# Four-layer graph network: both middle passages in batches of five tiles, and one scratch clear moved

## The diff under test

Passage 1 (layers 1 to 2): the collects of `betas` and of layer 1's sums are issued without waits between, with a semaphore for each batch; each batch of `xn` is updated, normed, staged, multiplied and stored by itself. ScalarE (ACT) takes a share of the copies out of PSUM. Passage 2 (layers 2 to 3): likewise, with layer 2's node network and layer 3's row products interleaved on PE for each batch. Biases `b_self`, `bias_rel`, `be1`, `b_l`, `b_r` become a 65th row of the weights against a row of ones. The reduction over the 8 relations becomes three additions by halves. `put3` is cleared after each group load of layer 2's gather. The layer norm has two whole-array steps merged. The one-hot comparisons read their ladder 0..127 from PSUM bank 7 and no longer from SBUF.

```diff
@@ SyncE @@
             def spill1a(g, s, use):
                 sp.wait_ge(got[s], use * 16 * K + 16 * K)
-                sp.dma_start(group_rows(spill1, g), g1[:, s, :, :]).then_inc(kept["1a"][s], 16)
-                clear_columns(sp, put3, g * K, K, 2, zero3_out)
+                sp.dma_start(group_rows(spill1, g), g1[:, s, :, :]).then_inc(kept[s], 16)
...
-            quads(sp, lambda g, s, uses: load_group("2", put2, z2, filled2, summed2, g, s, uses))
+            def load2(g, s, uses):
+                load_group("2", put2, z2, filled2, summed2, g, s, uses)
+                clear_columns(sp, put3, g * K, K, 2, zero3_out)
+            quads(sp, load2)
@@ GpSimd @@
+            def collect_batches(table, index, rows, landed):
+
+                for i in range(NT):
+                    pool.indirect_dma_start(out=rows[:, i, :], out_offset=None, in_=table[:, :],
+                                            in_offset=bass.IndirectOffsetOnAxis(ap=index[:, i:i + 1], axis=0)).then_inc(landed[i // NB], 16)
...
-            collect(1, betas, eidx, beta_n, before=0)
-            ready((agg_in, 16 * NT))
-            collect(1, state1, eidx, agg)
+            collect_batches(betas, eidx, beta_n, loops_in)
+            collect_batches(state1, eidx, agg, arrived)
...
-            collect(2, state2, eidx, agg2, before=2 * NT)
+            collect_batches(state2, eidx, agg2, ends_in2)
@@ ScalarE @@
-            deviation(2)
-            lift_only(3)
+            def ends2(b):
+                act.wait_ge(mixed, 15 + b + 1)
+                act.wait_ge(tab_out, b * 16 + 16 * (1 + 1 * NBATCH))
+                halves = bank(1).rearrange("p (j c) -> p j c", c=2 * HID)
+                act.activation(bn_rows[:, bass.ds(b * NB + 2, 2), :], halves[:, :, HID:2 * HID], ACT.Copy)
+                act.activation(tb2[:, 2:4, 0:HID], halves[:, :, 0:HID], ACT.Copy).then_inc(rows_up, 1)
+            for b in range(NBATCH):
+                deviation_of(2 + b, b)
+                if b:
+                    ends2(b - 1)
+                lift(3, b)
+            ends2(NBATCH - 1)
...
+            lift2(0)
+            hidden2(0)
+            for b in range(NBATCH):
+                if b < NBATCH - 1:
+                    lift2(b + 1)
+                deviation_of(7 + b, b)
+                if b < NBATCH - 1:
+                    hidden2(b + 1)
+                need(act, mixed_a, 10 + NB * b)
+                lift_turned(place(5, b), hT_c)
+                rows3_of(b)
@@ TensorE @@
-            batches_ahead(pe, turn2, mlp2, finish=out2)
...
-            products(5, lambda b: mix(5, b, wlr_full..., wla_full...))
+            def mix3(b):
+                turn_from(place(5, b), hst_c)
+                pe.wait_ge(lifted, place(5, b) + 1)
+                for j in range(NB):
+                    pe.matmul(bank(3)[:, NB * D + j * 2 * H:NB * D + (j + 1) * 2 * H], lhsT=hT_c[:, j, :],
+                              rhs=wla_full[:, :, :].rearrange("d a h -> d (a h)"), start=True, stop=True)
+                for j in range(NB):
+                    if j in (0, 4):
+                        pe.wait_ge(rows_up, NBATCH + 2 * b + (j == 4))
+                    if j in (1, 3):
+                        pe.wait_ge(taken_a, 10 + 3 * b + (j == 3))
+                    pe.matmul(bank(j % 3), lhsT=hT_c[:, j, :], rhs=wlr_full[:, :, :].rearrange("d a f -> d (a f)"), start=True, stop=True).then_inc(mixed_a, 1)
+            turn2(0)
+            mlp2(0)
+            for b in range(NBATCH):
+                out2(b)
+                if b < NBATCH - 1:
+                    turn2(b + 1)
+                    mlp2(b + 1)
+                mix3(b)
@@ VectorE @@
+            def norm_batch(use, b):
+
+                at = bass.ds(b * NB, NB)
+                col = [lnv[:, k, at] for k in range(4)]
+                step(dve.tensor_reduce(col[0], xn[:, at, :], AX.X, ALU.add))
+                step(dve.scalar_tensor_tensor(out=hn[:, at, :], in0=spread(col[0].unsqueeze(2), P, NB, D), scalar=-1.0 / D, in1=xn[:, at, :],
+                                              op0=ALU.mult, op1=ALU.add))
+                step(dve.tensor_tensor(agg[:, at, :], hn[:, at, :], hn[:, at, :], ALU.mult))
+                step(dve.tensor_reduce(col[1], agg[:, at, :], AX.X, ALU.add))
+                dve.sem_inc(root_in, 1)
+                dve.wait_ge(root_out, use + 1)
+                step(dve.reciprocal(col[3], col[2]))
+                step(dve.scalar_tensor_tensor(out=hn[:, at, :], in0=hn[:, at, :], scalar=0.0, in1=spread(col[3].unsqueeze(2), P, NB, D),
+                                              op0=ALU.max, op1=ALU.mult))
...
+            ladder = bank(7)[:, 0:P]
+            step(dve.tensor_copy(ladder, iota_row[:, 0:P]))
...
-                    dve.tensor_tensor(hots[:, h * K:h * K + K, :], spread(iota_row[:, 0:width].unsqueeze(1), P, K, width),
+                    dve.tensor_tensor(hots[:, h * K:h * K + K, :], spread(ladder[:, 0:width].unsqueeze(1), P, K, width),
...
-                    beats1n.done(dve.tensor_reduce(red1[:, lo:hi, :], prod1[:, lo:hi, :, :].rearrange("p j r c -> p j c r"), AX.X, ALU.add))
+                    for rows in (4, 2):
+                        beats1n.done(dve.tensor_tensor(prod1[:, lo:hi, 0:rows, :], prod1[:, lo:hi, 0:rows, :], prod1[:, lo:hi, rows:2 * rows, :], ALU.add))
+                    beats1n.done(dve.tensor_tensor(red1[:, lo:hi, :], prod1[:, lo:hi, 0, :], prod1[:, lo:hi, 1, :], ALU.add))
...
-            norm_relu(2)
+            def arrive1(b):
+
+                at = bass.ds(b * NB, NB)
+                dve.wait_ge(arrived[b], 16 * NB)
+                step(dve.tensor_tensor(xn[:, at, :], xn[:, at, :], agg[:, at, :], ALU.add))
+                norm_batch(2 + b, b)
+                stage(3, b, hn)
...
+            arrive1(0)
+            for b in range(NBATCH):
+                if b < NBATCH - 1:
+                    arrive1(b + 1)
+                nodes2(b)
...
-            batches_ahead(dve, stage2, nodes2b, early=True)
-            norm_relu(3)
-            node_phase(5, hn, nodes3)
+            stage2(0)
+            stage2(1)
+            for b in range(NBATCH):
+                nodes2b(b)
+                norm_batch(7 + b, b)
+                if b:
+                    dve.wait_ge(turned, place(5, b - 1) + 1)
+                dve.tensor_scalar(hst_c[:, :, :], hn[:, bass.ds(b * NB, NB), :], 1.0, None, ALU.mult).then_inc(staged, 1)
+                if b + 2 < NBATCH:
+                    stage2(b + 2)
+                nodes3(b)
```

More of the change, by code:

```diff
@@ L355, in gnn_program @@
         loaded = [sem(f"loaded{s}") for s in range(4)]
-        rows_in = {n: [sem(f"rows_in{n}_{h}") for h in range(w)] for n, w in (("2", 4), ("3a", 4))}
         got = [sem(f"got{s}") for s in range(4)]
-        kept = {n: [sem(f"kept{n}_{h}") for h in range(w)] for n, w in (("1a", 4), ("3a", 4))}
+        kept = [sem(f"kept{s}") for s in range(4)]
         states_out = [sem(f"states_out{s}") for s in range(4)]
@@ L364, in gnn_program @@
         agg_in = sem("agg_in")
+        loops_in, arrived = ([sem(f"{name}{b}") for b in range(NBATCH)] for name in ("loops_in", "arrived"))
+        rows_up = sem("rows_up")
+        ends_in2 = [sem(f"ends_in2_{b}") for b in range(NBATCH)]
         result_out = sem("result_out")
@@ L377, in gnn_program @@
         BACKWARD = (1, 3, 7, 9)
-        node_vec = {n: sem(f"node_vec{n}") for n in range(1, 7)}
+        node_vec = {n: sem(f"node_vec{n}") for n in (1, 2, 3, 4, 6)}
         norm_in, norm_out = sem("norm_in"), sem("norm_out")
@@ L433, in parts, with place @@
         def parts(s):
-            return ((0, 3, mixed_a, taken_a, {1: 0, 2: 5, 5: 10}[s]), (3, NB, mixed, taken, 5 * s))
+            return ((0, 3, mixed_a, taken_a, {1: 0, 2: 5}[s]), (3, NB, mixed, taken, 5 * s))
+        ENDS2 = [(4, 0), (4, 1), (5, 0), (4, 2), (5, 1), (4, 3), (5, 2), (4, 4), (5, 3), (5, 4)]
+        DVE3, ACT3 = (0, 2, 4), (1, 3)
+        def place(s, b):
+            return 20 + ENDS2.index((s, b))
         def batches_ahead(engine, prepare, body, early=False, finish=None):
@@ L579, in table2 @@
                 sp.wait_ge(taken, 15 + b + 1)
+                sp.wait_ge(rows_up, b + 1)
                 sp.sem_inc(turns, 1)
                 sp.dma_start(tab2.rearrange(by_node, i=NT)[:, bass.ds(b * NB, NB), :], tb2).then_inc(tab_out, 16)
-            batches(sp, table2)
+            for b in range(NBATCH):
+                table2(b)
             sp.dma_start(rows2.rearrange(by_node, i=NT), bn_rows).then_inc(rows_out, 16)
@@ L595, in load_group @@
                         sp.wait_ge(work3, (g - 4) * STEPS3 + READS3)
[L596 to L597 removed]
+                sp.dma_start(rows[:, s, :, :], group_rows(put_rows, g)).then_inc(loaded[s], 16)
+            def load2(g, s, uses):
+                load_group("2", put2, z2, filled2, summed2, g, s, uses)
+                clear_columns(sp, put3, g * K, K, 2, zero3_out)
+            quads(sp, load2)
             def table3(b):
[L601 removed]
```

(117 more changed lines are left out.)

108 lines of the change are left out of this document (46 added, 62 removed).

## The program it belongs to

```python
h = maximum(_layernorm(x), 0)                      # each layer
# layer 1, for each of 8 relations r:
alpha = w / denom[dst]
out += segment_sum(alpha[:, None] * (h @ W[r])[src], dst) + bias[r]
x = x + h @ W_self + b_self + out
# layer 2
h = maximum(_layernorm(x), 0)
m = sigmoid(relu(concat([h[src], h[dst]]) @ We1 + be1) @ We2 + be2) * h[src]
messages = concat([segment_max(m, dst), segment_sum(m, dst)])
x = x + relu(concat([messages, h]) @ Wn1 + bn1) @ Wn2 + bn2 + h
# layer 3
h = maximum(_layernorm(x), 0)
xl, xr = h @ W_l + b_l, h @ W_r + b_r              # 4 heads of 64
score = einsum(leaky_relu(xl[src] + xr[dst]), att) # softmax over the edges of dst, sum, feed-forward
```

## Baseline

| what | value |
|---|---|
| the profiled execution's own time / its span | 5238.84 us / 5236.9 us |
| busy: POOL, DVE, PE, ACT | 68%, 75%, 54%, 15% of the span |
| chain that ended last | POOL 43%, issue 20%, PE 16%, DVE 11%, DMA 7% |
| layer 1's collects: first issue, later issues | 2326.81 us, then one each 1.25 us |
| layer 1's collect of `betas`: idle after every five | 2.10 to 2.25 us |
| layer 2's collect: first issue, idle after every five | 3489.31 us, 2.36 to 2.48 us |
| DVE in passage 1, one batch of `nodes1b` | 11.8 us from L1862 to L1862, of that 6.0 us to the end of L1868, 2.73 us for the first L1866 |
| DVE ops of the layer norm, 128x1600 (five of them, and L1872) | 1.82 us each; L1487 0.99 us |
| DVE ops on 128x320 | 0.33 to 0.49 us |
| passage 2: first `nodes2b` on DVE (L1977), last one | 3508.61 us, 3541.07 us |
| passage 2: layer norm after it, to the first staging | 3542.12 to 3553.86 us |
| passage 2: PE for five tiles of layer 3's rows, 128x512 | 4.54 us when quick, 6.94 us in the first batch |
| L1536, DVE, in 480 to 680 us | 189 instructions, 140.3 us |
| POOL in 1310 to 1441 us, DVE busy all the time with L1700, which reads PSUM | 106 DMAs |
| DMA queues: MB moved in all | 1041.74 MB; `put3`'s clear is 98 x 1040 KB of it |

### Profiler output for the unedited kernel

The page is one execution under the profiler, slowest core; times in us unless marked ns, Lnnn a source line. Parts: engine busy times, 40 slices in busy tenths (PEclk is TensorE's granted clock), DMA queues, the critical chain, the costliest instruction groups (busy, mean ns, idle before and its releaser), DMA issues.

```text
span 5236.9 us, 62187 instructions
## 1 busy us (share of the span) xinstructions
PE 2819.4 (54%) x10695; PEld 1383.4 (26%) x10695; DVE 3951.2 (75%) x10482; ACT 777.7 (15%) x1979; POOL 3567.1 (68%) x3644
## 2 busy tenths in 40 slices
PE   5844277326675000014555555555777777738993
PEld 4522122104665000012222222222333333313332
DVE  8866999436999986655777777744888888889993
ACT  0000032110000025530222222210000000003331
POOL 4777777753777877755777777754777777725552
PEclk9999987657999555556777777667999999969996
DMA  9320266313444368852556656635999999938990
GB/s 348 139 89 9 76 228 225 126 63 123 165 159 159 122 234 301 298 182 88 182 179 183 181 180 179 182 96 204 307 309 313 308 311 308 311 123 285 332 324 21
DMA packets 458404, 1041.74 MB, mean 199 GB/s; under 512 B 129581, under 2 KB 247829, under 8 KB 427884
## 3 DMA queue, kind: packets, MB, share of 16 engines
q1 hardware_dynamic: 167018, 580.42, 30.8%
q0 software_dynamic: 131968, 217.09, 15.0%
q10 hardware_dynamic: 159234, 242.47, 13.3%
HBM read 560.07 MB, written 477.20 MB: 198 GB/s over the span
## 4 chain that ended last, share of the span: by engine, by line
POOL 43%; issue 20%; PE 16%; DVE 11%; DMA 7%; ACT 1%; DVEq 1%; POOLq 0%; ACTq 0%; SPq 0%
POOL arena L674 25%; POOL weights L707 16%; PE psum L1232 5%; PE psum L1233 4%; DMA arena<-tab,ring 4%; PE psum L1283 3%; DVE arena L2086 1%; DVE arena L1574 1%; DVE arena L1833 1%; PE psum L1066 1%; POOL agg L694 1%; DVE arena L2015 1%; POOL arena L694 1%; ACT arena L962 1%; DVE arena L1921 1%
## 5 line engine op out<-in xcount | busy, mean ns | idle before, releaser
L674 POOL DMA_INDIRECT arena<-tab,ring x2352 | 2313.4, 984 | 717.4 <-issue 697.0
L1232 PE MATMUL psum<-arena,ident 128*128 128x512 f32 x1176 | 791.3, 762 | 720.9 <-DMA arena<-tab,ring 537.2
L1574 DVE SCALAR_TENSOR_TENSOR arena<-arena,ns 128x64 f32<-128x64 f32 (+2 forms) x2351 | 870.1, 370 | 274.4 <-issue 74.8
L707 POOL DMA_INDIRECT weights<-arena x784 | 832.1, 1061 | 293.0 <-issue 238.7
L1233 PE MATMUL psum<-arena,ident 128*128 128x512 f32 x1176 | 723.0, 702 | 0.0
L1232 PEld LDWEIGHTS psum<-arena,ident 128*128 128x128 f32 x1176 | 265.0, 241 | 1142.7 <-issue 606.3
L777 POOL TENSOR_TENSOR arena<-arena,score 128x256 f32<-128x256 f32 x294 | 230.6, 809 | 256.8 <-issue 123.0
L1283 PE MATMUL psum<-arena,ident 128*128 128x512 f32 x784 | 362.8, 609 | 63.9 <-DVE arena L2086 63.8
L2015 DVE SCALAR_TENSOR_TENSOR arena<-psum,rowb 128x1024 f32<-128x1024 f32 x196 | 239.1, 1220 | 197.6 <-PE psum L1233 196.9
L1233 PEld LDWEIGHTS psum<-arena,ident 128*128 128x128 f32 x1176 | 271.7, 231 | 382.5 <-issue 382.5
L1154 PE MATMUL psum<-arena 64*128 64x400 f32 x512 | 159.4, 709 | 273.1 <-DVE arena L1633 265.1
(11 more groups left out here) (388 smaller groups left out, 4152.3 us busy)
## 6 DMA issues: line engine op xcount, KB each, us to landing
put<-zero SPq DMA_DIRECT2D x98, 1040.0 KB
arena<-put SPq DMA_DIRECT2D x98, 1040.0 KB, 7.5
spill<-arena ACTq DMA_DIRECT2D x98, 1024.0 KB, 5.4
arena<-spill SPq DMA_DIRECT2D x98, 1024.0 KB
state<-arena ACTq DMA_DIRECT2D x147, 512.0 KB, 3.6
weights<-zero SPq DMA_DIRECT2D x32, 1600.0 KB, 18.3
arena<-weights SPq DMA_DIRECT2D x32, 1600.0 KB, 7.5
put<-zero SPq DMA_DIRECT2D x14, 3584.0 KB
```

The source lines that it names most:

```text
L674: pool.indirect_dma_start(out=rows[:, h, k, :], out_offset=None, in_=table[:, :], in_offset=bass.IndirectOffsetOnAxis(ap=ring[:, h, word + ...
L707: pool.indirect_dma_start(out=weights0[:, :], out_offset=bass.IndirectOffsetOnAxis(ap=words0[:, g, k:k + 1], axis=0), in_=words0f[:, g, K ...
L1232: pe.matmul(place, lhsT=ident[:, :], rhs=rows_of[0][:, s, columns, 0:width], start=True, stop=False)
L1574: beats.add(dve.scalar_tensor_tensor(out=rows[:, s, k, :], in0=before, scalar=mark(ns, g, k), in1=rows[:, s, k, :], op0=ALU.mult, op1=ALU. ...
```

## Measured

New time over old: 0.9865, so faster.

The changed kernel takes 5164.31 us (median of four runs, 5160.24 to 5167.42), against 5234.65 us before on the same chip: 70 us less. The ratio is 0.9865, with a 95% interval of 0.9848 to 0.9882. The forecast was 5177 us, in a range of 5152 to 5200.

The account below looks back on a forecast made before the run. The prediction took the chain to run through GpSimd's waits for VectorE and TensorE in both passages, and through layer 0's scatter-adds. 25 + 14 + 18 + 1 = 58 us off 5235 gave 5177 us, range 5152 to 5200.

Parts of the forecast that it names:

- Passage 1: Between layers 1 and 2: shorter VectorE batches and collects without waits end the puts near 2429 instead of 2455, 25 us saved.
- Passage 2: Between layers 2 and 3: earlier collects and no separate layer norm end it at 3590 against 3603, 14 us saved.
- The one-hot stage: Layer 0's scatter-adds, to 1142 us: comparisons reading the ladder from PSUM no longer slow GpSimd, about 18 us over 155 us.
- five waits of 2.2 us: Between collects before layer 2: without them, 50 collects at 1.25 us from 2327 end at 2389.
- five chained batches: Between layers 2 and 3: each runs norm to node output in about 15 us; five from 3509 reach 3584.
- The moved clear: Layer 2's gather goes to some 0.87 DMA share, costing 3 us at most; layer 1 gets 3 us back.
- The rival by which a saturated DMA: Layer 2's gather: the clear saturates the DMA engines, costing 100 us, giving 5277 us; chance of any slower result 0.03.
- less layer-norm work before layer 1: Before layer 1: a shorter layer norm saves 1 us.

## Review

### Why the prediction was right, and which terms were off

The main cause of the 70 us is twofold. Some 35 us come from the two passages (22.6 and 12.7 in the traces), and about 26 us from a line of the change that has nothing to do with them: the one-hot comparisons during layer 0 read one operand from PSUM. Undoing that line alone brought the last scatter-add from 1113.8 to 1140.3 us; making it alone in the kernel before took 25.6 us off its time. The changed kernel without that line took 5196.6 us, 40 us less than before, and 40 and 26 add to 66 of the 70. Which part of the passages earned what is shown for one part only, the sum over relations; the rest is read from traces.

**The one-hot stage: mechanism right, size too small.** While GpSimd scatter-adds for layer 0, VectorE compares each edge's node number with a row 0..127. The forecast said that scatter-adds beside VectorE's SBUF comparisons come at 1.43 us each instead of 1.25, over 155 us, and gave this 18 us. The traces show 1.198 us busy against 0.958, each with 0.30 us of idle time behind it: 1.50 against 1.26 us. The 1.43 was 40 us divided by the 28 issues seen in that stretch, where an instruction at either edge is counted whole; the mean duration of the group, with the idle time behind it, was the number to take. The length was not short: the comparisons last 147 us (474.1 to 621.3 us). The stage was worth 26 us. The last scatter-add came 28.9 us sooner in all, of which 2.3 us stayed when that row was read from SBUF again. The Trainium skill, in "SBUF — State Buffer", section "Who interferes with whom", says that a VectorE instruction with two SBUF inputs contends with a GpSimd instruction that reads SBUF, and that one with at most one SBUF input, outside the two-port modes, does not. The traces agree in this. The same section calls the shared ports an exclusive lock, and infers that tensor_tensor does not hold up the making of DMA descriptors. These comparisons are tensor_tensor, and GpSimd's indirect DMAs beside them do take longer, so here the measurement decides. Blocking for the whole of an instruction is not seen either: VectorE is busy for 119.5 of 120 us, and GpSimd loses 0.24 us on an issue.

**Passage 1: 25 us forecast, 22.6 measured.** The forecast named five waits of 2.2 us between collects first, as if their going were a gain of 11 us. Its end time goes by VectorE, though: five batches of relation sums, then 12 us to the first rows, then 25 puts. This path held and the credit to the waits did not. With those five waits put back the kernel took 5164.73 us, no more than without, and passage 1 grew by 1.3 us. The trace of the kernel before (timelines of VectorE and GpSimd) could have told:

```profile
2395.54 0.29 DVE L1868 TENSOR_TENSOR xn<-xn,arena 128x128 f32<-128x128 f32 x1
2399.86 1.83 DVE L1872 TENSOR_TENSOR xn<-xn,agg 128x1600 f32<-128x1600 f32 x1 [4.03 <-DMA agg<-state,eidx]
...
2423.10 1.00 POOL L663 DMA_INDIRECT put<-arena,zidx  x1 [24.78 <-DVE arena L1886]
```

After the last relation sum VectorE stood idle for 4.03 us, until the last collect had landed. So the waits alone cost that kernel some 4 us at most and not 11: an estimate from the row, as no run takes them out alone.

The changed kernel:

```profile
2354.24 0.49 DVE L1995 TENSOR_TENSOR xn<-xn,agg 128x320 f32<-128x320 f32 x1
...
2367.55 1.00 POOL L681 DMA_INDIRECT put<-arena,zidx  x1 [9.19 <-DVE arena L2011]
```

The first put comes 23 us sooner after the first collect, from three pieces. VectorE's five batches of relation sums take 51.6 us in place of 61.1 (10.5 in place of 11.8 us for one in the middle). Its idle 4.0 us are gone. And from its first addition of layer 1's sums to the first put it needs 13.3 us with batches, where 23.2 us went by with the layer norm over 1600 columns in steps of 1.82 us. Of the first piece a run shows about half: with the relation sums as one tensor_reduce again, passage 1 grew by 4.9 us. The last piece is read from the traces and no run undoes it alone. The puts were forecast to end 102 us after the first collect; the last was issued at 104.0. (The forecast's own two times for this passage, 2455 and 2429, differ by 26 and not 25 us, and the first is a landing, the second as added up an issue.)

**Passage 2: 14 us forecast, 12.7 measured.** The forecast took five chained batches of about 15 us. The five row products start at 3460.74, 3475.98, 3490.42, 3503.49 and 3518.10 us, 13.1 to 15.2 us apart. So the layer norm, 11.7 us before (3542.12 to 3553.86 us), is no longer a stretch of its own, but TensorE, ScalarE and VectorE hand each batch on in turn. (The forecast's 3603 and 3590 differ by 13 and not 14 us.) The thirteen microseconds measured may understate it: of the five other kernels with this passage four took 106.3 to 107.2 us over it and one 110.8, a matter of the clock, told of below. No run undoes a part of this passage, so what the new order, the earlier collects and ScalarE's share of the copies give each stays open.

**The moved clear: forecast to cost 3 us at most and to give 3 back.** The zeroing of `put3` went from layer 1's gather to layer 2's. It cost nothing that can be seen. Layer 2's gather runs at 0.85 DMA share in place of 0.59, close to the 0.87 forecast, with the same 103 issues in 131 us; GpSimd's issue stays its limit. Given back were 2 us at the end of layer 1's gather. With the clear put back the kernel took 5174.33 us, by the ratio 8 us more, with intervals that overlap; where the other 6 would come from stays open. The rival by which a saturated DMA makes layer 2's gather a tenth longer (5277 us) did not come true.

**The sum.** Forecast 25 + 14 + 18 + 1 = 58 us, the 1 for less layer-norm work before layer 1 (0.7 measured); measured 70, and 74 between the two traces. From 58 to 74 the traces add 11 us up to the last scatter-add, 2 at the end of layer 1's gather and 7 in small pieces, 5 of them in layer 2's and layer 3's gathers, and take 4 from the passages. Those gathers scatter by 4 us between kernels that do not differ there, so what they add is no sure gain.

### What to carry to other kernels

When GpSimd's stream of indirect DMAs sets the time, look at what VectorE runs beside it: here fp32 comparisons with two SBUF inputs, one after another, lengthened each issue by a quarter (0.958 to 1.198 us), and moving one small, constant operand to PSUM took that away and cost VectorE 0.02 us of 0.78 at most. Before counting a removed wait as a gain, ask whether the engine then waits for something else; here 10 us won on the collects turned into 9 us of waiting for VectorE. And take a price from a group's mean duration and idle time, not from a count of instructions in a short stretch.

### What the runs showed of the hardware beyond this

**Two SBUF inputs, a second place.** The sum over relations by three additions has two SBUF inputs, tensor_reduce has one. In the three kernels with tensor_reduce all 25 collects of layer 1's sums, issued while VectorE works, take 0.94 to 0.98 us. In the five kernels with additions four to eight of the 25 take over 1.0 us, up to 1.35, and most stay at 0.94. In the changed kernel one such collect is

```profile
2328.34 1.30 POOL L709 DMA_INDIRECT agg<-state,eidx  x1 [0.30 <-issue]
```

So the slowing is uneven where such instructions come between others: it adds 1.6 us to the 50 collects there (62.9 us from first to last, 61.3 with tensor_reduce), which GpSimd's wait for VectorE hides.

**When the clock rises.** The same passage 2 took 106.3 to 107.2 us in four kernels and 110.8 to 110.9 in two. The difference goes with the moment at which TensorE's granted clock rises from 1.2 to 2.4 GHz. The first row runs over the first 20 us after the first collect, the second from 20 to 34 us. The changed kernel, where it rises late:

```profile
3430.60:3450.60 20.00, 9.52 (x30) 6.62 (x31) 1.86 (x5) 2.20 (x3) 15.12 (x17) 0.50 0.18 49
3450.60:3464.60 14.00, 12.27 (x39) 7.30 (x37) 5.40 (x15) 5.13 (x8) 8.49 (x9) 0.62 0.19 48
```

The kernel with the clear back in layer 1, where it rises early:

```profile
3437.10:3457.10 20.00, 9.30 (x38) 6.26 (x38) 3.00 (x7) 3.16 (x5) 15.12 (x16) 0.60 0.18 49
3457.10:3471.10 14.00, 12.41 (x53) 7.53 (x53) 6.38 (x18) 4.91 (x10) 8.85 (x10) 0.88 0.18 54
```

TensorE is equally busy in both second rows, 12.3 and 12.4 us of 14, but at 0.62 it gets through 39 instructions and at 0.88 through 53. Over the first 101 us after the first collect it is busy for 70.3 us in the two kernels of 110.8 and 110.9 us, and for 65.6 to 66.1 in the other four; these 4 us and more are the difference. Before its first instruction of the passage, 8 to 9 us after the first collect, TensorE had stood idle for some 19 us in both. The Trainium skill, in "TensorE: Matmul & The Clock Gate", section "Part 1: The HAM clock gate", says that the throttled state is the default and that activity releases it. By that rule TensorE, which enters this passage idle, starts at the low level; the rows agree, with 0.50 for the whole of the first 20 us in the changed kernel. Why the rise comes later in two kernels than in four, the runs do not show.
